# Waiting for x0r slot by slot, and reading the 36 rows behind it

### Which function is being tuned?

```python
e = stack([tbl_f[ids[:, f]] for f in range(39)], axis=1)      # (1024, 39, 16)
xk = e
for W in (f0, f1, f2):                                        # 128 outputs each
    z = einsum('bfd,bgd->bfgd', e, xk).reshape(b, f * g, d)
    xk = einsum('bpd,pm->bmd', z, W)
    outs.append(xk)
h = concatenate([sum(concatenate(outs, 1), -1), dense_ctx], 1)
h = maximum(h @ W_top1 + b_top1, 0)
h = maximum(h @ W_top2 + b_top2, 0)
y = h @ W_top3
```

### What does the change do?

Each slot's x0r transfer signals a semaphore of its own. ScalarE, VectorE and GpSimd wait at each slot for that slot's transfer; before, they waited at the first slot of a group for the four transfers together. SyncE issues the next group's 36 rows behind slots 1 to 3 of x0r instead of ahead of them.

```diff
-        x0r_in = [sem("x0r_in0"), sem("x0r_in1")]
+        x0r_in = [[sem(f"x0r_in{p}_{j}") for j in range(SLOTS_G)] for p in range(2)]
...
-        def x0r_ready(t, g):
+        def x0r_ready(t, g, j):
             if isinstance(t, int) and t == 0 and g < 2:
                 return x0r_copied, g + 1
-            return x0r_in[g % 2], (t * (GROUPS // 2) + g // 2) * SLOTS_G * 16
+            return x0r_in[g % 2][j], (t * (GROUPS // 2) + g // 2) * 16
...
-                                 ).then_inc(x0r_in[g % 2], 16)
+                                 ).then_inc(x0r_in[g % 2][j], 16)
...
             def side_rows(t, g, left):
 
                 stack_group(t, g)
+                x0r_slots(t, g, (1, 2, 3))
                 if left:
                     rest_group(*((t, g + 1) if g + 1 < GROUPS else (t + 1, 0)))
-                x0r_slots(t, g, (1, 2, 3))
...
                     if not first:
-                        sp.wait_ge(*x0r_ready(t - 1, g))
+                        for j in range(SLOTS_G):
+                            sp.wait_ge(*x0r_ready(t - 1, g, j))
...
-                if j == 0:
-
-                    pool.wait_ge(*x0r_ready(t, g))
+                pool.wait_ge(*x0r_ready(t, g, j))
...
-                    if j == 0:
-                        act.wait_ge(*x0r_ready(t, g))
+                    act.wait_ge(*x0r_ready(t, g, j))
...
-                    if j == 0:
-                        dve.wait_ge(*x0r_ready(t, g))
+                    dve.wait_ge(*x0r_ready(t, g, j))
```

### Where does the old version spend its time?

The page is one execution under the profiler, slowest core; times in us unless marked ns, Lnnn a source line. Parts: engine busy times, 40 slices in busy tenths (PEclk is TensorE's granted clock), DMA queues, the critical chain, the costliest instruction groups (busy, mean ns, idle before and its releaser), DMA issues. The chain is left out here.

```text
span 1281.0 us, 21317 instructions
## 1 busy us (share of the span) xinstructions
PE 1239.7 (97%) x5566; PEld 976.2 (76%) x5566; DVE 1012.8 (79%) x770; ACT 1012.2 (79%) x3637; POOL 918.5 (72%) x962
## 2 busy tenths in 40 slices
PE   6899999999999999999999999999999999999989
PEld 6567767877777777877778777877778777877767
DVE  2477877789867988788887898688887888779992
ACT  1477977788778989788887988788887888789961
POOL 7599877788787887688786888778876887842200
PEclk9799999999999999999999999999999999999999
DMA  6625555555555555545655565555565555553100
GB/s 188 184 52 81 80 80 80 78 56 42 77 75 79 79 80 80 75 17 71 80 80 79 80 77 61 44 63 80 80 80 79 63 41 70 72 79 7 42 17 1
DMA packets 778823, 90.55 MB, mean 71 GB/s; under 512 B 750504, under 2 KB 757160, under 8 KB 778496
## 3 DMA queue, kind: packets, MB, share of 16 engines
q1 hardware_dynamic: 768190, 84.42, 49.1%
q0 software_dynamic: 10240, 2.58, 1.8%
q10 hardware_dynamic: 322, 2.82, 0.5%
HBM read 76.47 MB, written 8.72 MB: 67 GB/s over the span
## 5 line engine op out<-in xcount | busy, mean ns | idle before, releaser
L613 ACT ACTIVATE scaled<-ring,x0r 128x128 f32<-128x128 f32 x3456 | 963.5, 443 | 198.3 <-PE ring L913 171.9
L774 DVE TENSOR_REDUCE x<-scaled 128x64 f32<-128x2560 f32 x256 | 719.3, 2810 | 0.1
L909 PE MATMUL ring<-W1h,x1h 128*128 128x512 f32 (+1 forms) x1280 | 573.8, 448 | 19.7 <-DVE scaled L757 10.8
L913 PE MATMUL ring<-W1h,x1l 128*128 128x512 f32 (+1 forms) x1280 | 496.7, 388 | 0.0
L910 PE MATMUL ring<-W1l,x1h 128*128 128x512 f32 (+1 forms) x1280 | 496.1, 388 | 0.0
L757 DVE TENSOR_TENSOR scaled<-ring,x0r 128x512 f32<-128x512 f32 x384 | 263.5, 686 | 212.7 <-PE ring L913 202.0
L457 POOL DMA_INDIRECT emb<-in_tables,idx x320 | 309.4, 967 | 80.3 <-issue 79.0
L469 POOL TENSOR_TENSOR moved<-moved 128x512 f32<-128x512 f32 (+1 forms) x217 | 280.2, 1292 | 64.3 <-DMA moved<-rows 63.2
L909 PEld LDWEIGHTS ring<-W1h,x1h 128*128 128x128 f32 x1280 | 242.2, 189 | 110.1 <-DVE scaled L757 28.7
L910 PEld LDWEIGHTS ring<-W1l,x1h 128*128 128x128 f32 x1280 | 242.7, 190 | 59.1 <-issue 20.9
L913 PEld LDWEIGHTS ring<-W1h,x1l 128*128 128x128 f32 x1280 | 241.2, 188 | 50.8 <-DVE x1l L737 0.4
(11 more groups left out here) (78 smaller groups left out, 407.5 us busy)
## 6 DMA issues: line engine op xcount, KB each, us to landing
moved<-rows SPq DMA_DIRECT2D x96, 512.0 KB, 5.2
moved<-rows SPq DMA_DIRECT2D x93, 78.0 KB
rows<-emb SPq DMA_DIRECT2D x96, 72.0 KB
emb<-in_tables,idx POOLq DMA_INDIRECT x320
moved<-rows SPq DMA_DIRECT2D x64, 40.0 KB
W<-in_w SPq DMA_DIRECT2D x1, 2496.0 KB, 9.9
W<-in_w ACTq DMA_DIRECT2D x1, 2496.0 KB, 10.7
x0r<-rows SPq DMA_DIRECT2D x120, 19.5 KB, 11.9
```

What stands on the lines that cost most here:

```text
L613: last = nc.scalar.activation(scaled[:, i % 2, pair, :, j2], ring[u % RING][:, (f - a) * CROSS:(f - a + 1) * CROSS], ACT.Copy, scale=x0r[: ...
L774: nc.vector.tensor_reduce(x2[:, i % X2_RING, cols], scaled[:, i % 2, :, cols, :].rearrange("p q m j -> p m q j"), AX.XY, ALU.add).then_inc ...
L909: nc.tensor.matmul(dst, x1h[:, g % 2, c], W1h[:, w], start=True, stop=False)
L913: nc.tensor.matmul(dst, x1l[:, g % 2, c], W1h[:, w], start=False, stop=True).then_inc(unit_made, 1)
```

### How fast was the old version?

| | |
|---|---|
| time, median of 3 | 1277.37 us |
| profiled execution | 1282.84 us, span 1281.0 us |
| granted TensorE clock | 0.993 |
| PE busy | 1239.7 us (97%) |
| ScalarE (ACT) busy | 1012.2 us (79%) |
| VectorE (DVE) busy | 1012.8 us (79%) |
| GpSimd (POOL) busy | 918.5 us (72%) |
| x0r transfers by SyncE | 120, 19.5 KB each, 11.9 us from issue to landing (median) |
| DMA packets | 778823, of these under 512 B 750504 |

### What did the forecast say?

TensorE was taken to bound the kernel, busy 34.71 of 35 us in a quiet stretch. Regaining 2.0 + 1.7 + 1.5 = 5.2 us gave 1277.4 - 5.2 = 1272.2 us, 8 in 10 between 1267.5 and 1277.5.

### Did it help?

About level: a run takes 0.21% less time than it did.

In 16 timed runs of each kernel side by side the changed kernel takes 1276.96 us (median; 1274.35 to 1279.48) and the kernel before 1279.36 us (1276.73 to 1282.57). The ratio is 0.9979, with a 95% interval from 0.9969 to 0.9988: faster by 0.2%, about half of the forecast gain. The profiled execution of the changed kernel took 1274.35 us.

What follows compares the result with a forecast made beforehand.

Steps and rivals of the forecast that it cites:

- Where the loss sits: First tile: ScalarE waits for x0r three times, 11.8 us in total, 4.0 us at most; all three should go.
- The sum: Three disturbed first-tile stretches: TensorE busy time rises to the quiet rate, 2.0 + 1.7 + 1.5 = 5.2 us gained.
- The fixed start: First tile: tacit assumption that the lost TensorE time, 5.2 us, is constant; no term for when execution starts.
- The 36 rows: SyncE's queue: rows leave some 13 us later, behind three x0r issues; GpSimd's chain about level, nothing taken off.
- The way to the other side: Early groups: late 36 rows delay GpSimd's products, TensorE stalls 2 to 3 us per group; 1281 us, slower 0.09.
- the remote case: First layer, early groups: TensorE stalls 2 to 3 us each through late GpSimd products, 1281 us; chance of slower 0.09.

### Why the forecast gain was twice the measured one

**Main cause.** The kernel got faster because ScalarE no longer waits, in the first tile, for the fourth x0r transfer of a group (x0r: the embeddings of a slot of 128 columns, one transfer a slot, four slots a group). These waits came to 11.8 and 10.5 us in two traces of the kernel before, and TensorE stood behind them for 5.0 and 3.9 us; after the change there are none. ScalarE's copies of the gram product mark how far the slots have come: from the 4th copy to the 16th, twelve slots took 111.5 and 111.3 us before, 106.5 and 108.1 us after, and 104.2 us is their quiet pace. With the waits by slot alone, without the move of the 36 rows, the waits for x0r were gone too, and the 16th copy came at 213.0 us, against 216.3 and 216.6 us before and 209.6 and 211.8 us with the whole change. It is the traces that show this; the timed runs with the waits by slot alone show no gain clear of noise (0.9998, from 0.9976 to 1.0020). The gain of the whole change stayed at 2.4 us by the medians (ratio 0.9979, from 0.9969 to 0.9988) and not at the 5.2 us forecast.

**Where the loss sits: right.** The forecast put the whole effect into three waits of ScalarE in the first tile and none into the other seven. From the 32nd gram copy on both kernels run at one pace: the 96 copies that follow take 875.1 us before and 875.4 us after.

**The sum: wrong, and this is the step that failed.** Three stretches of the first tile (110 to 150, 150 to 185 and 185 to 220 us), in which TensorE was busy for less than at its quiet pace, were taken to rise to that pace, 2.0 + 1.7 + 1.5 us, and nothing was taken off for waits that come up behind the ones that go. They rose by 0.9, 1.8 and 1.5 us, which is 4.1 us. The 1.1 us that are missing in the first of them are one stop of TensorE, 1.25 us long, for the stacked pairs (products of fields that the first layer reads). These pairs had been ready, but the transfer that stacks them stands in SyncE's queue behind the next group's store and shift; it went out 6.3 us after the pairs were made, and 6.9 us in the second trace, where the stop was 1.15 us. In the kernel before it was as late (7.0 us), but TensorE, held up by the x0r wait ahead of it, came to it without a stop. With this transfer issued ahead of the shift, the changed kernel had no such stop and the three stretches reached 39.70, 34.70 and 34.68 us, the full 5.2 us of the forecast; it ran at 0.9968 (0.9949 to 0.9987) of the kernel before, which its interval does not set apart from the change alone.

The size was also read from one trace. In a second trace of each kernel the same stretches add up to 105.0 us before and 106.2 us after, 1.2 us apart. The mean of the two pairs is 2.7 us, near the 2.4 us of the timed runs. In that second trace of the change TensorE stood 2.5 us more for stacked pairs, at 111.9 us (0.8 us in the first). That is ahead of the first x0r wait of the kernel before, so it is not something that those waits had hidden. It goes with the start of the execution and perhaps with the x0r transfers that now follow directly behind; its cause stays open.

**The fixed start: a tacit assumption that failed.** The forecast treated the lost time as a constant. In two traces of the kernel before, one of it with the stacking transfer issued earlier and one with TensorE held up by 48 extra transposes, the 16th gram copy comes at 216.0 to 216.6 us, although the 4th comes anywhere from 104.8 to 108.5 us. A hold-up of TensorE there cost that kernel no time that shows (ratio 1.0004, from 0.9988 to 1.0020), since the x0r waits shrank by as much. The changed kernel does not absorb it fully: its 16th copy moved from 209.6 and 211.8 us to 212.7 us. So with a late start the change has less to give, 3.3 us at that mark in place of 4.4 to 7.0 us, and the moment of the start varies from trace to trace.

**The 36 rows: right.** They were expected to leave some 13 us later and GpSimd to come out level. In one group they left 12.4 us later. GpSimd's waits for shifted rows went from 63.2 to 64.4 us over the run, and its 28.6 us of waits for x0r are gone. That it became freer brings nothing: its waits for the gram products grew from 72.6 to 81.3 us.

**The way to the other side** was that the 36 rows land late, GpSimd hands over its products late, and TensorE stalls at the first layer for 2 to 3 us in each early group. TensorE did stall at the first layer, but at two places in each trace of the change, for 0.8 and 1.25 us in the first and 2.5 and 1.15 us in the second. The reason given was not the one seen: with the stacking transfer ahead of the shift, and the 36 rows still behind x0r, the stalls were gone, and with the 36 rows in their old place TensorE still waited 1.4 us once. The stall behind the x0r waits belonged into the sum, not into the remote case.

**What stays open.** The traces show 4.4 to 7.0 us at the 16th copy and the timed runs 2.4 to 2.8 us. Of the 4.4 to 7.0 us, 1.1 to 2.2 us were there before the 4th copy, where it isn't shown that the change does anything. From the 32nd copy on the changed kernel loses 0.3 to 0.5 us, nearly all between the 120th and the 122nd copy. The first turn of the loop, 35.1 to 39.4 us for four slots in ten traces with no visible relation to the change, adds chance of the same size as the gain. Of the executions that were timed without a trace only the time and the mean granted clock are known. They go together: of 35 executions of the kernel before on one chip the fastest (1269.42 us) had 0.996 and the slowest (1285.74 us) 0.991. Which of the two follows from the other isn't shown. The changed kernel beside them had 0.9936 in the mean and the kernel before 0.9933, so the clock can explain little of the gain. The shares of the two parts of the change in the time could not be told apart either: 0.9998 for the waits by slot, 0.9986 for the order, with overlapping intervals.

### What carries over to other kernels?

When a wait on a closed loop of queue, transfers and engines goes, look for the next wait of that loop before counting the gain. Here that is every transfer which stands in the same queue behind something that it does not need. Price a wait by what the engine behind it loses, not by its length (11.8 us of ScalarE's waiting were 5.0 us of TensorE's), and read it from more than one trace: a stage that is paced from elsewhere swallows a late start as well as an early one, so an early engine gains only what the next link allows.

### What did the runs show of the hardware?

A short stop of TensorE can cost more than its length. At the first turn of the loop the kernel before had TensorE idle for 2.84 us behind ScalarE, and the matmuls that follow are slow (start, duration, us):

```profile
354.19 0.80 PE L909 MATMUL ring<-W1h,x1h 128*128 128x512 f32 x1 [2.84 <-ACT scaled L613]
354.78 0.63 PE L910 MATMUL ring<-W1l,x1h 128*128 128x512 f32 x1
355.21 0.63 PE L913 MATMUL ring<-W1h,x1l 128*128 128x512 f32 x1
355.63 0.63 PE L909 MATMUL ring<-W1h,x1h 128*128 128x512 f32 x1
```

At the same place the changed kernel had it idle for 1.73 us, and the matmuls kept their length:

```profile
346.43 0.50 PE L906 MATMUL ring<-W1h,x1h 128*128 128x512 f32 x1 [1.73 <-ACT scaled L612]
346.76 0.39 PE L907 MATMUL ring<-W1l,x1h 128*128 128x512 f32 x1
346.99 0.40 PE L910 MATMUL ring<-W1h,x1l 128*128 128x512 f32 x1
```

The mean granted clock was 0.79 over the 8 us around it before (part of them at the lower level of 1.2 GHz, the rest at 2.4 GHz) and 1.00 after:

```profile
350.00:358.00 8.00, 5.16 (x16) 3.79 (x15) 4.45 (x3) 5.01 (x20) 7.28 (x8) 0.79 0.59 80
```

```profile
341.00:349.00 8.00, 5.90 (x24) 3.82 (x23) 6.25 (x7) 3.98 (x17) 7.20 (x8) 1.00 0.53 51
```

Slow matmuls start 0.42 to 0.43 us apart, the others 0.23 us. The Trainium skill (TensorE: Matmul & The Clock Gate, under "Wait — 56ns, not 53.3ns?") gives 426.7 ns at the lower clock and 215.7 ns at the full one for 512 columns. The trace agrees with the first and is a little longer than the second.

The length of the stop does not settle it. Behind a stop of 2.52 us, in the kernel with only the 36 rows moved, the matmuls took 0.63 us and the clock was 0.79 over 146 to 154 us; behind the stop of 2.50 us in the second trace of the change they kept 0.39 us, and the clock was 1.00 over 109 to 117 us.

An x0r transfer of 19.5 KB took 8.6 and 8.8 us from issue to landing (medians of two traces) after the change and 11.9 and 10.3 us before, although the transfer itself is the same and only its place in the queue and the waits around it were changed. With the waits by slot alone it was 11.7 us.
